# Half of the own context's values projected at the end of the shared projection, with a table load and the output projection moved

## What was changed

- The values of own chunks 6 to 11 (of 12) are projected in `Keys`, in the ticks at and behind its last block, with the three passes of before. Their context rows go through the same split as a 25th and a 26th block (500 and 250 columns); their weights are loaded at tick 64 and split on ACT and POOL. Six evictions on ACT put them in buffers of `Keys`.
- At the start of the quantised attention SP stores them to memory in six transfers, ahead of its other transfers; `projection_stored`, on which SP, ACT and POOL wait, now includes them. They are loaded to their place in the own context's stretch, behind the query weights. `OwnKeys` makes values for chunks 0 to 5 only.
- The second half of the rounded keys is held on the core for 19 blocks instead of 21; the others go through memory.
- ACT computes one small exponential at the start of the quantised attention.
- The output projection is cut in three. `project_heads` makes two matmuls for each of 8 steps: steps 0 to 2 come ahead of the last products of the grouped attention, steps 3 to 5 behind them in the same block, steps 6 and 7 where all were before. The profile of before counts 32 rows for these 16 matmuls.

```diff
-HELD = 21 * BLOCK
+HELD = 19 * BLOCK
+EARLY_OWN = 6
+OWN_FROM = M // CH - EARLY_OWN
+OWN_BLOCKS = -(-EARLY_OWN // QC)
...
+OWN_WEIGHTS = QC * (NG - 8)
+OWN_MADE = {QC * NG: (0,), QC * NG + 1: (1, 2), QC * NG + 2: (3,), QC * NG + 4: (4, 5)}
+OWN_OUT = {QC * NG + 1: (0,), QC * NG + 2: (1, 2), QC * NG + 3: (3,), QC * NG + 5: (4, 5)}
...
# Keys.sync
+        if n == OWN_WEIGHTS:
+            sp.wait_ge(sem["split"], 3)
+            sp.dma_start(self.w[:, :, :], dram["L3_wv_ctx"]).then_inc(sem["own_loaded"], 16)
...
# Keys.scalar
+        def own_out(c):
+            act.wait_ge(sem["own_made"], c + 1)
+            if c == 0:
+                last = NG - KVB
+                act.wait_ge(self.v_stored[last % 2], 32 * (last // 2 + 1))
+                act.wait_ge(sem["rounded"], last + 1)
+            if c == QC:
+                act.wait_ge(sem["vtop"], NG)
+            act.activation(self.own_place(c), core.ps[0:CH, c % 4, :], ACT.Copy).then_inc(sem["own_out"], 1)
...
# Keys.tensor
+        def make_own(c):
+            q = NG + c // QC
+            pe.wait_ge(sem["c_lo"], q + 1)
+            if c == 0:
+                pe.wait_ge(sem["own_lo"], 1)
+                pe.wait_ge(core.queries_done.sem, core.queries_done.at(1))
+            if c >= 4:
+                pe.wait_ge(sem["own_out"], c - 3)
+            steps = [(k, x, y) for k in range(KC) for x, y in PASSES]
+            for k, x, y in steps:
+                last = pe.matmul(core.ps[0:CH, c % 4, :], self.cp[:, q % 2, x, k, c % QC * CH:(c % QC + 1) * CH],
+                                 self.own_wp[:, y, k, :], start=((k, x, y) == steps[0]), stop=((k, x, y) == steps[-1]))
+            last.then_inc(sem["own_made"], 1)
...
 def projection_stored(core, eng):
+    eng.wait_ge(core.own_v_stored, 16 * EARLY_OWN)
...
# quantised attention, SP, then ACT
+            for c in range(EARLY_OWN):
+                sp.dma_start(dram["own_v"][c], core.own_values_made[c]).then_inc(core.own_v_stored, 16)
             projection_stored(core, sp)
...
+            act.activation(first_exp[:, :], core.lnb[0:TR, :], ACT.Exp)
             projection_stored(core, act)
...
# OwnKeys.tensor
-        if n < NCH:
+        if n < OWN_FROM:
             if n:
                 pe.wait_ge(sem["v_out"], n)
             make(n, 1)
...
# grouped attention, PE
+            pe.wait_ge(core.own_v_loaded, 16)
...
+            wait(pe, "ga_probs_dve", 2 * (UNITS - 2) + 1)
+            wait(pe, "ga_o_out", KG - 1)
+            pe.wait_ge(signal(core, "wo_loaded").sem, 16)
+            project_heads(core, pe, range(0, 3))
             products(KG - 1, first)
             products(KG - 1, second)
+            project_heads(core, pe, range(3, AHEAD))
...
+def project_heads(core, pe, part):
+    half = HG // 2
+    for h in part:
+        for i in range(2):
+            last = pe.matmul(core.banks[i * SIDE:i * SIDE + S, 0, 0:D], core.qT[:, PROJECTED[h][i], :],
+                             core.wo[:, PROJECTED[h][i], :], start=(h == 0), stop=(h == half - 1))
+    return last
+PROJECTED = [(2 * h, 2 * h + 1) for h in range(HG // 2)]
+AHEAD = 6
...
# stage_load_late
+        sp.wait_ge(core.own_v_stored, 16 * EARLY_OWN)
+        sp.dma_start(core.V[0:CH, OWN_FROM:NCH, :], dram["own_v"].rearrange("c p d -> p c d")).then_inc(core.own_v_loaded, 16)
```

More of the change, by code:

```diff
@@ L820, in _ @@
         dve.tensor_scalar(core.q_minus[:, :], pt[0:TR, KC, 0:NTILE], -1.0, None, ALU.mult).then_inc(sig["q_neg"].sem, 1)
+    core.queries_done = sig["q_neg"]
     return stage
 NTICK = QC * NG + 2 * QC
+OWN_WEIGHTS = QC * (NG - 8)
+OWN_MADE = {QC * NG: (0,), QC * NG + 1: (1, 2), QC * NG + 2: (3,), QC * NG + 4: (4, 5)}
+OWN_OUT = {QC * NG + 1: (0,), QC * NG + 2: (1, 2), QC * NG + 3: (3,), QC * NG + 5: (4, 5)}
 CT, KVB = 3, 2
@@ L848, in __init__ @@
             "loaded", "bias_loaded", "split", "made", "biased", "floored", "sc_made", "scaled", "rounded", "sc_turned", "sc_out", "v_sized", "c_hi", "c_lo", "turned", "out",
-            "vtop", "first_hi", "first_lo")}
+            "vtop", "first_hi", "first_lo", "own_loaded", "own_hi", "own_lo", "own_made", "own_out")}
         self.ct_loaded = [nc.alloc_semaphore(name=f"kv_ct_loaded{j}") for j in range(CT)]
@@ L866, in __init__ @@
         self.ident_h = sb("ident_h", [128, 128], FP16)
+        self.own_wp = sb("own_wp", [128, 2, KC, KW], F32R)
         self.ps = st.enter_context(nc.psum_tensor("kv_ps", [128, KV_BANKS, 512], F32))
@@ L878, in close, with rows_of, own_place @@
         self.core.retired = [*self.sem.values(), *self.ct_loaded]
+        self.core.own_values_made = [self.own_place(c) for c in range(EARLY_OWN)]
+    def rows_of(self, q):
+        return min(BLOCK, (EARLY_OWN - (q - NG) * QC) * CH) if q >= NG else BLOCK
+    def own_place(self, c):
+        return self.kv[:, 0, c, :] if c < QC else self.va[:, 2 * (c - QC):2 * (c - QC) + 2, :].rearrange("p a d -> p (a d)")
     def turn_of(self, q, h):
@@ L896, in load @@
                 sp.wait_ge(sem["c_lo"], q - CT + 1)
-            sp.dma_start(self.ct[:, q % CT, :, :],
-                         dram["ctxT"].rearrange("(k p) m -> p k m", p=128)[:, :, q * BLOCK:(q + 1) * BLOCK])\
+            name, at = ("ctxT", q * BLOCK) if q < NG else ("own_ctxT", OWN_FROM * CH + (q - NG) * BLOCK)
+            n = self.rows_of(q)
+            sp.dma_start(self.ct[:, q % CT, :, 0:n], dram[name].rearrange("(k p) m -> p k m", p=128)[:, :, at:at + n])\
               .then_inc(self.ct_loaded[q % CT], 16)
@@ L945, in sync @@
         if part == 1:
-            if CT <= q + CT - 1 < NG:
+            if CT <= q + CT - 1 < NG + OWN_BLOCKS:
                 load(q + CT - 1)
@@ L973, in vector @@
             dve.tensor_tensor(self.wp[:, 1, :, :], self.w[:, :, :], self.wp[:, 0, :, :].bitcast(F32), ALU.subtract)\
-               .then_inc(sem["split"], 1)
+               .then_inc(sem["split"], 2)
             dve.wait_ge(sem["first_hi"], 1)
@@ L1036, in context_lo @@
             pool.wait_ge(sem["c_hi"], q + 1)
-            pool.tensor_tensor(self.cp[:, q % 2, 1, :, :], self.ct[:, q % CT, :, :], self.cp[:, q % 2, 0, :, :].bitcast(F32),
+            n = self.rows_of(q)
+            pool.tensor_tensor(self.cp[:, q % 2, 1, :, 0:n], self.ct[:, q % CT, :, 0:n], self.cp[:, q % 2, 0, :, 0:n].bitcast(F32),
                                ALU.subtract).then_inc(sem["c_lo"], 1)
@@ L1050, in gpsimd @@
         q, part = divmod(n, QC)
-        if part == 0 and q + 1 < NG:
+        if n == OWN_WEIGHTS + 2 * QC + 2:
+            pool.wait_ge(sem["own_hi"], 1)
+            pool.tensor_tensor(self.own_wp[:, 1, :, :], self.w[:, :, :], self.own_wp[:, 0, :, :].bitcast(F32), ALU.subtract)\
+                .then_inc(sem["own_lo"], 1)
+        if part == 0 and q + 1 < NG + OWN_BLOCKS:
             if q == 0:
@@ L1065, in context_hi @@
                 act.wait_ge(sem["made"], QC * (q - 1))
-            act.activation(self.cp[:, q % 2, 0, :, :], self.ct[:, q % CT, :, :], ACT.Copy).then_inc(sem["c_hi"], 1)
+            n = self.rows_of(q)
+            act.activation(self.cp[:, q % 2, 0, :, 0:n], self.ct[:, q % CT, :, 0:n], ACT.Copy).then_inc(sem["c_hi"], 1)
         def size(q):
@@ L1120, in scalar @@
                 out(q - 2, 0)
-            if q + 1 < NG:
+            if q + 1 < NG + OWN_BLOCKS:
                 context_hi(q + 1)
@@ L1127, in scalar @@
             out(q - 2, 1)
+        if n == OWN_WEIGHTS + 2 * QC + 1:
+            act.wait_ge(sem["own_loaded"], 16)
+            act.activation(self.own_wp[:, 0, :, :], self.w[:, :, :], ACT.Copy).then_inc(sem["own_hi"], 1)
+        for c in OWN_OUT.get(n, ()):
+            own_out(c)
     def tensor(self, pe, n):
@@ L1134, in make @@
             if m == 0:
-                pe.wait_ge(sem["split"], 2)
+                pe.wait_ge(sem["split"], 3)
             if m == 0:
@@ L1166, in tensor @@
         q, part = divmod(n, QC)
+        if part != 1:
+            for c in OWN_MADE.get(n, ()):
+                make_own(c)
         if part == 3 and q - 1 == NG - 1:
@@ L1172, in tensor @@
             turn(q - 2, 1)
+        if part == 1:
+            for c in OWN_MADE.get(n, ()):
+                make_own(c)
 UNIT, PIECE, KROW = 1024, 2048, 128
@@ L1252, in stage_quantised_attention @@
         same_query = sb("same_query", [TR, QT], F32)
-        rz, over = sb("rz", [TR, 1], F32), sb("over", [TR, 1], F32)
+        rz, over, first_exp = sb("rz", [TR, 1], F32), sb("over", [TR, 1], F32), sb("first_exp", [TR, 1], F32)
         ident_h = sb("ident_h", [128, 128], FP16)
@@ L1681, in make_values @@
         def make_values():
-            pe.wait_ge(own_keys.sem["v_out"], NCH)
+            pe.wait_ge(own_keys.sem["v_out"], OWN_FROM)
             for k in range(KC):
@@ L1878, in scalar @@
                .then_inc(sem["squared"], 1)
-            act.wait_ge(sem["v_made"], c + 1)
-            act.activation(core.V[0:CH, c, :], self.ps[0:CH, OWN_BANKS, :], ACT.Copy).then_inc(sem["v_out"], 1)
+            if c < OWN_FROM:
```

(12 more changed lines are left out.)

## What the kernel has to compute

```python
# layer 2: all 8 x 1500 = 12000 context rows are keys and values of every token
kv = cond @ Wkv + bkv                       # 12000 x 512, 16 heads of 16
q, k = fq_sym(q * scale), fq_sym(k)         # rounded to 127 steps, a scale for each row and head
v = fq_sym(v, axis=keys)                    # one scale for each column
attn = fq_unsigned(softmax(q @ k.T))        # 255 steps
x = x + (attn @ v) @ Wp + bp
...
# layer 3: only the own batch element's 1500 context rows
k_ctx = rms_norm(ctx @ wk_ctx)              # 1500 x 512, 4 heads of 128
v_ctx = ctx @ wv_ctx                        # 1500 x 512
out = softmax(q @ concat(k_ctx, k).T * scale + mask) @ concat(v_ctx, v)
x = x + out @ wo                            # 16 heads of 128 -> 256
```

## Baseline

| | us |
|---|---|
| median of 3 executions (542.66 to 545.1) | 544.24 |
| the profiled execution: its own time | 542.33 |
| the profiled execution: span of the slowest core, core 4 (others 531.6 to 539.9) | 540.5 |
| PE busy on that core | 466.3 (86%) |
| DVE busy | 412.2 (76%) |
| ACT busy | 271.3 (50%) |
| POOL busy | 187.6 (35%) |
| DMA, all packets | 84.92 MB |

### One profiled run, no edit

How to read it: one execution, slowest core, us unless ns; L and a number is a source line. 1 busy time by engine, 2 the same in 40 slices (tenths; PEclk the granted TensorE clock), 3 DMA queues, 4 the chain that set the end, 5 groups by cost and what they waited for, 6 DMA issues and landing times. The chain is left out here.

```text
span 540.5 us, 9511 instructions; the slowest of 8 cores (531.6 to 540.5 us)
## 1 busy us (share of the span) xinstructions
PE 466.3 (86%) x3471; PEld 335.3 (62%) x3471; DVE 412.2 (76%) x833; ACT 271.3 (50%) x446; POOL 187.6 (35%) x110
## 2 busy tenths in 40 slices
PE   2898889889998999935799899998888997999877
PEld 1565657556666777720667567777766475788744
DVE  4688789958579999979799868998575587787252
ACT  2225344433333444420999868999452466344112
POOL 0343444414335666419982009005022450000000
PEclk9999799989999999969799979999998999799979
DMA  7996464899653978867759883400480004960000
GB/s 211 253 317 204 127 159 117 247 276 310 190 146 92 270 201 235 250 186 190 193 136 214 196 177 109 127 1 3 134 318 0 0 2 131 307 247 0 1 1 5
DMA packets 64684, 84.92 MB, mean 157 GB/s; under 512 B 7505, under 2 KB 53375, under 8 KB 64383
## 3 DMA queue, kind: packets, MB, share of 16 engines
q1 hardware_dynamic: 64425, 84.20, 55.3%
q10 hardware_dynamic: 214, 0.12, 0.2%
HBM read 70.04 MB, written 14.27 MB: 156 GB/s over the span
## 5 line engine op out<-in xcount | busy, mean ns | idle before, releaser
L1144 PE MATMUL kv_ps<-kv_wp,kv_cp 128*125 128x512 f32 x576 | 153.1, 413 | 11.2 <-DVE kv_cp L976 10.5
L1144 PEld LDWEIGHTS kv_ps<-kv_wp,kv_cp 128*125 128x125 f32 x576 | 105.8, 192 | 39.4 <-issue 15.2
L1480 DVE CUSTOM_DVE_ANT_0 qa_t<-qa_ps,key_scale 128x1024 f32<-128x1024 f32 x84 | 98.3, 1193 | 9.5 <-DMA key_scale<-scales_dram 4.5
L1571 ACT ACTIVATE qa_r<-qa_t,qa_bias,q_scale 128x2048 f16<-128x2048 f32 (+1 forms) x42 | 86.0, 2047 | 0.2
L1037 POOL TENSOR_TENSOR kv_cp<-kv_ct,kv_cp 128x1000 fp32r<-128x1000 f32 x23 | 53.9, 2342 | 88.0 <-ACT kv_cp L1066 88.0
L994 DVE TENSOR_TENSOR kv_kv<-kv_ps,kv_bias 125x512 f32<-125x512 f32 x96 | 64.6, 677 | 14.9 <-PE kv_ps L1144 13.6
L1388 PEld LDWEIGHTS qa_pt<-qa_ident_h,qa_r 128*128 128x128 f16 (+1 forms) x658 | 42.5, 100 | 32.9 <-ACT qa_r L1571 15.7
L1377 PE MATMUL qa_ps<-keys_place,q_block 128*128 128x512 bf16 (+3 forms) x196 | 52.5, 395 | 10.2 <-DVE qa_rmax L1480 6.6
L1388 PE MATMUL qa_pt<-qa_ident_h,qa_r 128*128 128x128 f16 (+1 forms) x658 | 52.2, 224 | 9.4 <-ACT qa_r L1571 7.5
L1045 POOL TENSOR_TENSOR kv_k<-kv_kv,kv_rs 125x1024 f16<-125x1024 f32 x24 | 46.5, 1938 | 32.2 <-DVE kv_rs L1017 32.2
L1336 POOL TENSOR_TENSOR qa_vh<-place,wp 128x1024 f16<-128x1024 f32 (+1 forms) x18 | 40.3, 2271 | 44.4 <-PE qa_pv_ps L1405 35.9
(11 more groups left out here) (344 smaller groups left out, 752.5 us busy)
## 6 DMA issues: line engine op xcount, KB each, us to landing
kv_ct<-in_ctxT SPq DMA_DIRECT2D x24, 500.0 KB, 6.7
place<-v_dram SPq DMA_DIRECT2D x22, 512.0 KB, 5.4
v_dram<-kv_kv SPq DMA_DIRECT2D x24, 448.0 KB
key_scale<-in_L1w SPq DMA_DIRECT2D x4, 1536.0 KB, 12.1
key_scale<-scales_dram SPq DMA_DIRECT2D x24, 250.0 KB, 5.1
key_scale<-scales_dram SPq DMA_DIRECT2D x22, 256.0 KB, 6.8
place<-in_L1w SPq DMA_DIRECT2D x2, 1536.0 KB, 17.0
place<-in_L3w SPq DMA_DIRECT2D x2, 1536.0 KB, 17.0
```

The costliest lines, as they stand in the source:

```text
L1144: last = pe.matmul(self.ps[0:CH, m % KV_BANKS, :], self.cp[:, q % 2, x, k, c * CH:(c + 1) * CH], self.wp[:, y, k, :], start=((k, x, y) == ...
L1480: dve.tensor_tensor_reduce(out=t[:, piece % TSLOTS, at:at + m], in0=ps[:, n % 2, 0:m], in1=core.key_scale[0:TR, u * UNIT:u * UNIT + m], sc ...
L1571: act.activation(r[:, piece % RSLOTS, 0:m], t[:, piece % TSLOTS, 0:m], ACT.Exp, bias=bias[:, i % 2:i % 2 + 1], scale=core.q_scale[:, i:i + ...
```

## Timing with the edit

The edit cost 3.1% of the run time.

The changed kernel is slower: 560.23 us (median of 4; 556.54 to 560.34) against 543.45 us for the kernel before (median of 4; 541.38 to 545.1), a ratio of 1.031 (95% interval 1.027 to 1.035). The forecast was 539.5 us.

What follows compares the result with a forecast made beforehand. No engine full at the handover, TensorE nearly full in the own context's stretch, where VectorE becomes the limit. Sum: -5.5 + 2.3 - 1.3 + 0.5 + 0.5 - 1.2 = -4.7 us, giving 539.5 us, range 535.4 to 542.8.

Steps and rivals of the forecast that it cites:

- The stores: Start of the quantised attention: six stores move POOL's start by about 5 us, mostly hidden, counted as +0.5 us.
- The strongest way to the other side: Stores delay the first tile by 5 us beyond the 2.3, own stretch shrinks only 2 us: +3.3 us, 547.5 us.
- The own context's stretch: Six value chunks, 8.8 us, leave TensorE there; VectorE keeps its work and becomes the limit, so -5.5 us.
- The handover from the shared projection to the attention: Four moved value chunks fit beside the rounding wait, two do not; next block starts about 2.3 us later.
- the table load: Between the first tile's maxima and exponentials, 1.28 us; loading it earlier gives 1.3 us back.
- The output projection: Rows moved around the last products save 1.4 us, less about 0.2 at the change of block: -1.2 us.
- The extra work inside the projection: Extra splitting and weight load inside the projection of keys and values, counted as +0.5 us.

## Looking back

### Why the prediction was wrong

The main cause, stated outright: the change puts a wait on DMA into the start of the quantised attention and lengthens another one in its middle, and the two cost about 18 us. The stores of the own values cost 12. Without them, and nothing else taken back (their values read from rows of the input instead), the changed kernel falls from 560.2 to 547.8 us, and such stores put alone on the kernel before raise it from 542.8 to 554.6. Holding 19 blocks of the second half of the keys instead of 21 costs 6: that edit alone raises the kernel before from 543.1 to 549.1 us. 11.8 and 6.1 make 17.9; measured were 16.8, so all the rest of the change together brought about 1 us. That 1 us is a small difference of larger numbers: the 95% interval of the 6.1 alone goes from 3.6 to 9.0.

The steps named below are means of the 8 cores. The quantised attention has 7 tiles; a tile is counted as scored when ScalarE computes its bias, and the pass of the fourth is the only one that needs both halves of the keys.

- **The stores were forecast as nearly free; this step failed.** The prediction moved POOL's start by 5 us, called that "mostly hidden" and counted 0.5 us. Counted from the start of the attention, POOL starts at 15.1 us instead of 3.8, so it moved by 11.3. The missing price was the speed of the transfer: 1.5 MB in transfers of 125 rows at a DMA share of 0.31, 14.3 us to the release. The same bytes with the rows cut into 112 and 13 took 8.5 us at a share of 0.69, and two whole transfers instead of six still 14.6 us, so the rows decide. The Trainium skill, "DMA: Bandwidth & Descriptors", section "Why a DMA increments its semaphore by 16 and not by 1", says that a transfer uses the largest number of engines up to 16 that divides the slowest dimension of both its source and its target. By that rule 125 rows get 5 of 16, which is 0.3125: the trace agrees with 0.31. The kernel before already cuts its value stores into 112 and 13 rows, which could have been seen in its code.
- **What the delay reaches was half seen.** The strongest way to the other side that was named was this one: stores that hold back scales and values, a first tile late by 5 us more, and 547.5 us. The first tile was indeed late by 5.7 us (scored 22.3 us behind the start of the attention instead of 16.6). What was not followed is SP's order. SP issues the loads of values, each of which waits for POOL, and only behind them the scales of the second half and the keys that are not held on the core. So the delay comes back a second time, between the scores of the third tile and those of the fourth: on the kernel before, the stores alone lengthen that step from 21.2 to 27.1 us, and the load of the keys is issued 17.0 us into it instead of 11.3. The bound of that case was too low by the second half of its own cause.
- **The smaller held part was not priced at all; a term was missing.** It is one line of the diff, and the trace of before already showed TensorE waiting 3.6 us, on its slowest core, for the load that the line makes larger. 625 KB instead of 375 take 7.4 us instead of 4.7, are issued one scale load later and are needed one unit of 1024 keys earlier. Alone: 6.1 us. With the load in two parts the same edit costs 2.9 us (545.66 against 542.78); what the rest is made of stays open.
- **The own context's stretch was to shrink by 5.5 us and shrank by 1.6 (63.9 to 62.3).** That VectorE becomes the limit was right, but the 5.5 was worked out from no row, and it was too large: VectorE, with POOL, already was the limit behind the query projection. From its normed key chunk 6 to its normed key chunk 11 VectorE takes 15.76 us in both kernels, 13.25 of them busy. TensorE's work in that part was hidden before, so taking it away gave nothing there.
- **The handover from the shared projection to the attention was to cost 2.3 us and cost 1.6 (12.6 to 14.2); the table load was to give 1.3 and gave about 1.** The step from the first tile scored to the second is 19.8 to 20.1 us in the kernels without the early load and 18.6 to 18.9 in the four that have it. The Trainium skill, "ScalarE activation tables: per-element evaluation and per-set limits", section "What a function is on this engine", puts such a load at 1283 ns. The trace of before agrees with 1.28 us.
- **The output projection was to save 1.2 us and saved 0.9.** From the last transposes to its end it is 9.6 us instead of 10.4. The whole stretch of grouped attention and projection fell from 64.1 to 60.9 us; kernels that lack the change here had 63.0 to 64.1 and those that have it 60.9 to 61.0, so about 2.3 us are the change's. Where the rest beyond the projection comes from was not tried.
- **The extra work inside the projection was given 0.5 us.** The last two chunks of the shared projection start at 228.2 us instead of 226.1, and at 227.3 to 229.1 in the other kernels with that work, against 225.9 to 226.8 in those without. The difference of about 2 us is small beside the spread of the cores (219.7 to 232.9), and its cause stays open.

With the gains at their measured sizes (-1.6, -2.3, -1) and the losses of handover and projection (+1.6, +2), everything but the two waits comes to about -1 us. The work that was taken off TensorE was mostly hidden. Stores that cost nothing would not have saved the change: without them it still took 547.8 us against 543.1, because of the smaller held part.

### What to carry to other kernels

A store that is added ahead of a wait is priced by its landing, not by its issue: look at the number of rows it has and at the DMA share of a transfer of the same shape in the trace. When a queue's issuer falls behind, follow its whole order of issues down to the last load, and ask at each which engine already waits for it; here a delay at 245 us was paid again at 320, and a release late by only 4.5 us was still paid there. And a buffer that is made smaller to make room is a change of its own, with a transfer that grows, starts later and is needed sooner.

### What the runs showed of the hardware

Transfers of 125 rows ran on 5 of the 16 DMA engines (share 0.31 to 0.34, 112 to 123 GB/s), whether they were six of 250 KB or two, and from two different buffers; with 112 and 13 rows the share was 0.69 and the rate 194 GB/s. While VectorE set the pace of the first tile and TensorE waited between its scores, the granted clock of TensorE was 0.68 in the mean of 245.4 to 259.8 in the changed kernel, that is, 1.2 GHz instead of 2.4 for a good part of it; in the kernel before with the stores alone it was 0.50 in the whole of 241.9 to 256.1. The stores are not needed for that: in the kernel before it was 0.50 on cores 0 and 7 from 240 to 256, and 0.92 on core 4. It cost little: two of VectorE's units of 1024 keys took 2.50 us at the lower clock (starts at 252.31 and 254.81) and 2.29 at the higher (248.82 and 251.11 in the kernel before).
